# Where two pieces of elementwise work stand: the output norm of an attention layer, and the split of a block's hidden values in a mixture-of-experts loop

## The chip, the cores and the metric

One NeuronCore of one Trainium2 chip runs the whole program. The metric is the device time of one execution in microseconds. Below, PE is TensorE, DVE VectorE, ACT ScalarE, POOL GpSimd and SP the engine that issues most DMAs.

## The reference

The input `x` is (8, 256, 256): 8 sequences of 256 tokens with 256 features, 2048 tokens in all. Four pairs of layers follow each other, each pair a cross attention over a context of 77 rows (a0 to a3) and a mixture-of-experts feed-forward layer (f0 to f3), each added to `x` through a gate, `tanh(g)`. Two of the eight layers matter here.

- Attention a1 has 16 heads of 64, with normalised queries and keys, and a layer norm of its own on the output: `y = softmax(q k) v Wo`, then `(y - mean) / sqrt(var + 1e-5) * gain`, and this is added to `x`.
- Feed-forward f3 routes each token to 2 of 8 experts; an expert is `silu(x W1) * (x W3)` (256 hidden values), times `W2`. Two more experts are shared by all tokens.

The layer after a1 (f1) starts with the layer norm of `x`, which needs the mean and variance of all 2048 rows.

## The kernel before

The residual `x` stays in on-chip memory as `residual`, 16 tiles of 128 tokens by 256 features. Each layer is a block of instruction streams, one for each engine, with semaphores between them, and all engines meet between layers. The order of the instructions on each engine is written by hand.

**The attention loop** (`attend`). A loop over steps `s` runs on all engines in the same order. A batch (a sequence) takes 4 steps. In a step PE does scores of a later group (L1871), projects queries of a later batch (L1832), turns the softmax rows (L1881), weighs values (L1908), and once for each batch multiplies by `Wo` (L1918), into one PSUM bank that is "spare" (two banks in turns for five uses). DVE copies this output out (`add_output`, L2144: PSUM to `y_all`, which lies in the buffer `context_w`, and `bn_stats`, L2146, which gives the statistics of each of its 2 tiles). Then, for a1 alone (`own`), still batch by batch:

- DVE aggregates the statistics (L2150) and adds epsilon (L2152); POOL raises to the power -0.5 (`add_normed`, L2053);
- a step later DVE applies mean and scale to 2 tiles (`apply_norm`, L2172); POOL multiplies by the gain (L2056) and adds to `x` (L2060);
- two steps later DVE takes the statistics of the new `x` (`normed_statistics`, L2179).

The loop goes on for three steps past the last work of PE, for the last batch. POOL's other work in the loop is one power for each half batch (L2075), which the softmax needs.

**The expert loop of f3** (`routed_experts`). The tokens are sorted by expert into 23 blocks of 256. Float32 operands are split into a high and a low part (`_h`, `_l`), and a product is made of three matmuls. For block b PE runs `first(b + 1)` (24 matmuls, L1058), `turn(b + 2)` (4 transposes, L1078), `second(b)` (12 matmuls, L1068), in this order. ACT and DVE in the body for block b, after the change of index that the loop makes:

```python
# ACT, before                              # DVE, before
activate(b)       # silu, L1147            gated(b)          # silu * second half, L1202
take(b + 1)       # L1136, L1137           split_block(b+1)  # block_l of b + 1, L1216
round_hidden(b)   # hidden_h, L1141        low(hidden_l)     # L1216, waits for "rounded"
w1h, result, w2h  # L1174, L971, L1180     w1l, w2l          # L1216
```

`take(b + 1)` copies the transposed block out of PSUM twice (whole and rounded). `split_block(b + 1)` makes its low part, for which `first(b + 1)` waits (semaphore `block_low`). `second(b)` waits for `hidden_l` (`lowered`). For block 0 `take` and `split_block` of the next block were done ahead, and the last block has no next one, so 21 bodies hold them. In f0 and f1 (gelu, relu) the high part of the hidden values is made on DVE, and `split_block` stands behind it already.

Of the kernel before, what the change touches and what calls it, by code (L numbers as in the profile page):

```python
# [23 lines left out]
P = 128  # L24
# [837 lines left out]
def routed_experts(env, scope, n, t):  # L862
# [78 lines left out]
    def begins(b):  # L941

        return isinstance(b, int) and b == 0
# [188 lines left out]
    def scalar(act):  # L1132
# [6 lines left out]
        def round_hidden(v, q):  # L1139
            act.wait_ge(sems["hidden_out"], v + (1 + HIDDEN0))  # L1140
            nc.scalar.activation(hidden_h[q][:], hidden[q][:], ACT.Copy).then_inc(sems["rounded"], 1)  # L1141

        def activate(v, q, bias):

            if silu:
                act.wait_ge(hid_ready, v * HB + (HC + READY0))
                nc.scalar.activation(silus[q][:], hid_ps(q)[:, 0:HC, :], func).then_inc(sems["silu_out"], 1)  # L1147
                return
# [7 lines left out]
        def shared_blocks(blocks, v0):  # L1156
            for j in range(len(blocks) * shared):
                activate(v0 + j, (v0 + j) % 2, None if silu else b1s[j % shared])

        def body(b, i, s, ahead):  # L1160
            for u in range(per_expert):
# [3 lines left out]
                activate(v + U0, k % 2, None if silu else b1[k])  # L1165
                if u == 0 and not begins(b) and ahead >= 1:
                    take(b + 1, (s + 1) % 2)
                if silu:
                    round_hidden(v + U0, k % 2)
# [26 lines left out]
    def vector(dve):  # L1196
# [25 lines left out]
        def body(b, i, s, ahead):  # L1222
            for u in range(per_expert):
                v, q = b * per_expert + u, (s * per_expert + u) % 2
                if silu:
                    gated(v + U0, q)
                    if not begins(b) and ahead >= 1:
                        split_block(b + 1, (s + 1) % 2)
# [6 lines left out]
                if u == 0 and not silu and not begins(b) and ahead >= 1:  # L1235
                    split_block(b + 1, (s + 1) % 2)
# [457 lines left out]
def attend(env, scope, n, t):  # L1694
# [35 lines left out]
    if own:  # L1730
# [4 lines left out]
        sq_rows = sb("sq_rows", [P, SEQ])  # L1735
        qss = sb("qss", [P, TPB, HALF])
# [12 lines left out]
    if mask == "window":  # L1749
# [5 lines left out]
        "y_ready", "y_out", "inv_spread", "inv_out", "topped", "stats", "var_done", "rstd_done", "applied", "gained", "added")}  # L1755
# [62 lines left out]
    with nc.Block() as block:  # L1818
# [124 lines left out]
        def _(act):  # L1943
# [71 lines left out]
            for s in range(FIRST, LAST):  # L2015
# [9 lines left out]
                if scores_at(s) is not None:  # L2025
                    exps(scores_at(s))

# [21 lines left out]
        if own:  # L2049
            def add_normed(pool, b):  # L2050
                tiles = slice(b * TPB, (b + 1) * TPB)
                pool.wait_ge(sems["var_done"], b + 1)
                nc.gpsimd.tensor_tensor(env["rstd"][:, tiles], env["var"][:, tiles], env["half"][:, tiles],  # L2053
                                        ALU.pow).then_inc(sems["rstd_done"], 1)
                pool.wait_ge(sems["applied"], b + 1)
                nc.gpsimd.tensor_tensor(y_all[:, tiles, :], y_all[:, tiles, :],  # L2056
                                        t["gain"][:].unsqueeze(1).to_broadcast([P, TPB, D]), ALU.mult).then_inc(
                                            sems["gained"], 1)
                pool.wait_ge(sems["gained"], b + 1)
                nc.gpsimd.tensor_tensor(x[:, tiles, :], x[:, tiles, :], y_all[:, tiles, :], ALU.add).then_inc(  # L2060
                    sems["added"], 1)

            @block.gpsimd
            def _(pool):
# [6 lines left out]
                for h in range(2 * NBATCH):  # L2071
# [5 lines left out]
                    if h >= 5 and h % 2 == 1:  # L2077
                        add_normed(pool, (h - 5) // 2)
                for b in range(NBATCH - 2, NBATCH):
                    add_normed(pool, b)  # L2080

        @block.vector
        def _(dve):
# [55 lines left out]
            def add_output(b):  # L2139
# [3 lines left out]
                if own:  # L2143
# [3 lines left out]
                    last.then_inc(sems["y_out"], 1)  # L2147
                    dve.wait_ge(sems["y_out"], b + 1)
                    for tile in range(b * TPB, (b + 1) * TPB):
                        last = nc.vector.bn_aggr(env["mv"][:, tile, :], env["stats"][:, tile, :])  # L2150
                    step.then(last)
                    nc.vector.tensor_scalar(env["var"][:, where], env["mv"][:, where, 1], EPS, None,  # L2152
# [188 lines left out]
```

## Time and profile before

| what | value |
|---|---|
| time, three executions | 2221.68, 2231.26, 2230.45 us, median 2230.45 |
| the profiled execution | 2221.68 us, its span 2219.8 us |
| TensorE clock granted, mean | 0.905 of full |
| busy share: PE, PE weight load, DVE, ACT, POOL | 81%, 65%, 58%, 46%, 21% |
| attention loop of a1 | about 606 to 857 us |
| expert loop of f3 (23 blocks) | about 2024 to 2153 us |

How to read it: shares are means over eight layers with different limits. A line of a timeline has the start in us from the start of the span, the time that the merged instructions took, engine, source line, operation, what is written and read, and in brackets the idle time ahead of it with what released the engine. The clock is the part of TensorE's full clock that was granted in a stretch: 1.00 is 2.4 GHz and 0.50 is 1.2 GHz.

### The profile page before, as it was taken

The page shows a single profiled execution, that of the slowest core. Times are in us where ns is not written, and L with a number is a line of the kernel's source. Part 1 is how long each engine was busy: PE and PEld are TensorE (multiplying, and loading weights), DVE is VectorE, ACT ScalarE, POOL GpSimd, SP SyncE. Part 2 cuts the span into 40 slices and gives each one's busy share as a digit, 9 for nine tenths or more (in the row PEclk, how much of TensorE's full clock was granted, in tenths as well). Part 3 has the DMA queues.
Part 4 walks back from the last instruction along what each step waited for, and adds up shares of the span by engine and source line. Part 5 has one row for each costly group of instructions (what it writes and reads, how often), then busy time and mean ns, then how long its engine had stood idle before and what let it go on. Part 6 is the DMA issues. An engine that isn't in the chain of part 4 may idle for free. (4 is left out here: it accounts for less than half of the span.)

```text
span 2219.8 us, 31174 instructions
## 1 busy us (share of the span) xinstructions
PE 1795.6 (81%) x11180; PEld 1434.0 (65%) x11180; DVE 1277.3 (58%) x2211; ACT 1015.1 (46%) x1826; POOL 456.4 (21%) x379
## 2 busy tenths in 40 slices
PE   3996899938399996399999099998699759879895
PEld 2663799813277773299999048886367536558884
DVE  5784377554345553278887446765633569734653
ACT  1561477404377762167675034453233225424750
POOL 2002300234523321500000620000300223332014
PEclk9997899969799997599999599999689979979998
DMA  2005377430000003456664400000100000064753
GB/s 75 1 1 203 137 228 234 142 95 0 0 1 1 1 1 120 171 182 228 208 224 150 146 18 1 1 1 12 44 1 1 16 11 1 5 241 146 233 160 100
DMA packets 118544, 196.60 MB, mean 89 GB/s; under 512 B 24369, under 2 KB 84701, under 8 KB 117324
## 3 DMA queue, kind: packets, MB, share of 16 engines
q1 hardware_dynamic: 108922, 169.86, 23.0%
q0 software_dynamic: 9216, 25.18, 3.5%
q8 instruction: 72, 1.18, 0.2%
q14 instruction: 46, 0.38, 0.1%
q10 hardware_dynamic: 288, 0.00, 0.0%
HBM read 143.36 MB, written 51.64 MB: 88 GB/s over the span
## 5 line engine op out<-in xcount | busy, mean ns | idle before, releaser
L1058 PE MATMUL psum<-f_block_h_sb,f_w1h_sb 128*128 128x256 f32 x736 | 215.0, 292 | 28.3 <-DVE f_block_l_sb L1216 12.1
L1045 POOL DMA_INDIRECT f_w_sb<-sorted_y,f_rows x96 | 93.1, 970 | 638.4 <-DMA sorted_y<-f_result_sb 600.4
L1058 PE MATMUL psum<-f_block_l_sb,f_w1h_sb 128*128 128x256 f32 x736 | 210.9, 287 | 0.0
L1058 PE MATMUL psum<-f_block_h_sb,f_w1l_sb 128*128 128x256 f32 x736 | 210.7, 286 | 0.0
L1068 PE MATMUL psum<-f_w2h_sb,f_hidden_h_sb 128*128 128x256 f32 x644 | 187.7, 292 | 2.1 <-DVE f_hidden_l_sb L1216 1.2
L1068 PE MATMUL psum<-f_w2h_sb,f_hidden_l_sb 128*128 128x256 f32 x644 | 182.1, 283 | 0.0
L1068 PE MATMUL psum<-f_w2l_sb,f_hidden_h_sb 128*128 128x256 f32 x644 | 182.1, 283 | 0.0
L1832 PE MATMUL psum<-a_xT_sb,a_wq_sb 128*128 128x256 f32 x640 | 158.6, 393 | 16.8 <-DMA a_seen_sb<-in_seen 6.0
L1058 PEld LDWEIGHTS psum<-f_block_h_sb,f_w1h_sb 128*128 128x128 f32 x736 | 143.7, 195 | 36.9 <-issue 29.7
L1988 ACT ACTIVATE a_probsT_sb<-psum 77x1024 f32<-77x1024 f32 (+1 forms) x128 | 130.9, 1023 | 63.2 <-PE psum L1881 61.0
L1153 ACT ACTIVATE f_hidden_sb<-psum,f_b_sb 128x256 f32<-128x256 f32 x276 | 116.1, 472 | 76.2 <-PE psum L1058 76.0
L1918 PE MATMUL psum<-a_wo_sb,a_attT_sb 128*128 128x256 f32 x640 | 145.3, 382 | 3.3 <-DVE a_attT_sb L2136 1.9
L1832 PEld LDWEIGHTS psum<-a_xT_sb,a_wq_sb 128*128 128x128 f32 x640 | 120.9, 197 | 39.7 <-issue 6.7
L1058 PEld LDWEIGHTS psum<-f_block_h_sb,f_w1l_sb 128*128 128x128 f32 x736 | 143.9, 196 | 0.0
L1058 PEld LDWEIGHTS psum<-f_block_l_sb,f_w1h_sb 128*128 128x128 f32 x736 | 143.9, 196 | 0.0
L1881 PE MATMUL psum<-identity,a_probs_sb 128*77 128x128 f32 (+1 forms) x1024 | 138.3, 276 | 5.3 <-DVE a_inv_sb L2126 2.9
L1881 PEld LDWEIGHTS psum<-identity,a_probs_sb 128*77 128x77 f32 (+1 forms) x1024 | 114.9, 140 | 37.9 <-issue 15.9
L1918 PEld LDWEIGHTS psum<-a_wo_sb,a_attT_sb 128*128 128x128 f32 x640 | 120.1, 192 | 20.3 <-ACT a_attT_sb L2010 2.7
L1068 PEld LDWEIGHTS psum<-f_w2h_sb,f_hidden_h_sb 128*128 128x128 f32 x644 | 123.5, 192 | 3.1 <-DVE f_hidden_l_sb L1216 2.8
L1068 PEld LDWEIGHTS psum<-f_w2l_sb,f_hidden_h_sb 128*128 128x128 f32 x644 | 123.5, 192 | 0.0
L1068 PEld LDWEIGHTS psum<-f_w2h_sb,f_hidden_l_sb 128*128 128x128 f32 x644 | 123.3, 191 | 0.0
L1036 POOL DMA_INDIRECT sorted_x<-f_xn_all,f_rows x96 | 94.7, 986 | 120.8 <-DVE f_rows L381 92.4
(282 smaller groups left out, 4056.2 us busy)
## 6 DMA issues: line engine op xcount, KB each, us to landing
f_w_sb<-in_f_w SPq DMA_DIRECT2D x161, 512.0 KB, 5.3
sorted_x<-f_nothing_sb SPq DMA_DIRECT2D x3, 5888.0 KB, 21.3
f_block_rows_sb<-sorted_x SPq DMA_DIRECT2D x69, 256.0 KB, 2.8
sorted_y<-f_result_sb SPq DMA_DIRECT2D x69, 256.0 KB, 2.2
f_w_sb<-in_f_w SPq DMA_DIRECT2D x23, 256.0 KB, 4.0
residual<-in_x SPq DMA_DIRECT2D x1, 2048.0 KB
context_w<-in_a_wk SPq DMA_DIRECT2D x2, 1024.0 KB, 5.1
context_w<-in_a_wv SPq DMA_DIRECT2D x2, 1024.0 KB, 7.7
```

The lines of the kernel that those rows point to most:

```text
L1036: nc.gpsimd.indirect_dma_start(xs, bass.IndirectOffsetOnAxis(ap=t["rows"][:, j:j + 1], axis=0), t["xn_all"][:, j % TILES, :], None).then_i ...
L1045: nc.gpsimd.indirect_dma_start(gathered[j % RING], None, ys, bass.IndirectOffsetOnAxis(ap=t["rows"][:, col:col + 1], axis=0)).then_inc(sem ...
L1058: last = nc.tensor.matmul(hid_ps(q)[:, m, :], w, rhs, start=(j == 0), stop=(j == len(parts) - 1))
L1068: last = nc.tensor.matmul(y_ps[h], v, w, start=(begin and j == 0), stop=(end and j == len(parts) - 1))
L1153: nc.scalar.activation(hidden[q][:, m, :], hid_ps(q)[:, m, :], func, bias=bias[:, 0, m:m + 1]).then_inc(sems["hidden_out"], 1)
L1832: last = nc.tensor.matmul(bank[:, s * SEQ:(s + 1) * SEQ], w[:, k, c * P:(c + 1) * P], xT[:, k, b * SEQ:(b + 1) * SEQ], start=(k == 0), sto ...
L1881: last = nc.tensor.transpose(psum[0:keys, 4 + part, h * P:(h + 1) * P], probs[g % 2][:, 4 * part + h, :], ident[:])
L1918: last = nc.tensor.matmul(bank[:, tile * D:(tile + 1) * D], attT[:, c, tile * P:(tile + 1) * P], wo[:, c, :], start=(c == 0), stop=(c == N ...
L1988: nc.scalar.activation(probsT[h % 2][:, :, tile * P:(tile + 1) * P].rearrange("p (a h) k -> p a h k", a=2), psum[0:keys, 4:6, :].rearrange ...
```

## The change

Two parts, independent of each other.

1. In f3's expert loop ACT rounds the hidden values of block b right behind the silu, ahead of `take(b + 1)`, and DVE makes `hidden_l` of block b ahead of `split_block(b + 1)`. No instruction is added or removed. The code of f0 and f1 issues what it did.
2. In a1 the output norm leaves the loop. In the loop DVE only copies the output and takes its statistics. Behind the loop DVE aggregates all 16 tiles, POOL raises all to the power at once, DVE makes `shift_by = -mean * rstd`, ACT applies scale and shift to 16 tiles, POOL multiplies by the gain in four groups of 4 tiles, and DVE adds each group to `x` and takes its statistics.

```diff
@@ routed_experts, scalar
-        def round_hidden(v, q):
-            act.wait_ge(sems["hidden_out"], v + (1 + HIDDEN0))
-            nc.scalar.activation(hidden_h[q][:], hidden[q][:], ACT.Copy).then_inc(sems["rounded"], 1)
-
-        def activate(v, q, bias):
+        def activate(v, q, bias, split):
             if silu:
                 act.wait_ge(hid_ready, v * HB + (HC + READY0))
                 nc.scalar.activation(silus[q][:], hid_ps(q)[:, 0:HC, :], func).then_inc(sems["silu_out"], 1)
+                if split:
+                    act.wait_ge(sems["hidden_out"], v + (1 + HIDDEN0))
+                    nc.scalar.activation(hidden_h[q][:], hidden[q][:], ACT.Copy).then_inc(sems["rounded"], 1)
                 return
...
-                activate(v + U0, k % 2, None if silu else b1[k])
+                activate(v + U0, k % 2, None if silu else b1[k], True)
                 if u == 0 and not begins(b) and ahead >= 1:
                     take(b + 1, (s + 1) % 2)
-                if silu:
-                    round_hidden(v + U0, k % 2)
@@ routed_experts, vector
                 if silu:
                     gated(v + U0, q)
-                    if not begins(b) and ahead >= 1:
-                        split_block(b + 1, (s + 1) % 2)
                     dve.wait_ge(sems["rounded"], v + 1)
...
                 low(hidden_l[q], hidden[q], hidden_h[q], "lowered")
-                if u == 0 and not silu and not begins(b) and ahead >= 1:
+                if u == 0 and not begins(b) and ahead >= 1:
                     split_block(b + 1, (s + 1) % 2)
@@ attend, scalar, behind the loop
+            if own:
+                act.wait_ge(sems["shift_done"], 1)
+                for q in range(QUADS):
+                    for tile in range(4 * q, 4 * q + 4):
+                        last = nc.scalar.activation(y_all[:, tile, :], y_all[:, tile, :], ACT.Identity,
+                                                    scale=env["rstd"][:, tile:tile + 1],
+                                                    bias=shift_by[:, tile:tile + 1])
+                    last.then_inc(sems["applied"], 1)
@@ attend, gpsimd
-            def add_normed(pool, b):
...
-                    if h >= 5 and h % 2 == 1:
-                        add_normed(pool, (h - 5) // 2)
-                for b in range(NBATCH - 2, NBATCH):
-                    add_normed(pool, b)
+                pool.wait_ge(sems["var_done"], 1)
+                nc.gpsimd.tensor_tensor(env["rstd"][:], env["var"][:], env["half"][:], ALU.pow).then_inc(
+                    sems["rstd_done"], 1)
+                for q in range(QUADS):
+                    tiles = slice(4 * q, 4 * q + 4)
+                    pool.wait_ge(sems["applied"], q + 1)
+                    nc.gpsimd.tensor_tensor(y_all[:, tiles, :], y_all[:, tiles, :],
+                                            t["gain"][:].unsqueeze(1).to_broadcast([P, 4, D]), ALU.mult).then_inc(
+                                                sems["gained"], 1)
@@ attend, vector
-                    last.then_inc(sems["y_out"], 1)
-                    dve.wait_ge(sems["y_out"], b + 1)
-                    for tile in range(b * TPB, (b + 1) * TPB):
-                        last = nc.vector.bn_aggr(env["mv"][:, tile, :], env["stats"][:, tile, :])
-                    step.then(last)
-                    nc.vector.tensor_scalar(env["var"][:, where], env["mv"][:, where, 1], EPS, None,
-                                            ALU.add).then_inc(sems["var_done"], 1)
-                    return
...
-            for s in range(FIRST, LAST + 3):
+            for s in range(FIRST, LAST + 1):
...
-                if own and output_at(s - 2) is not None:
-                    apply_norm(output_at(s - 2))
-                if own and output_at(s - 4) is not None:
-                    normed_statistics(output_at(s - 4))
...
+            if own:
+                dve.wait_ge(sems["y_out"], NBATCH)
+                emit_statistics(nc, dve, y_all, env, sems["stats"], sems["var_done"], ready=True)
+                dve.wait_ge(sems["rstd_done"], 1)
+                nc.vector.scalar_tensor_tensor(shift_by[:], env["mv"][:, :, 0], -1.0, env["rstd"][:], ALU.mult,
+                                               ALU.mult).then_inc(sems["shift_done"], 1)
+                for q in range(QUADS):
+                    tiles = slice(4 * q, 4 * q + 4)
+                    dve.wait_ge(sems["gained"], q + 1)
+                    nc.vector.tensor_tensor(x[:, tiles, :], x[:, tiles, :], y_all[:, tiles, :], ALU.add).then_inc(
+                        sems["added"], 1)
+                    dve.wait_ge(sems["added"], q + 1)
+                    for tile in range(4 * q, 4 * q + 4):
+                        nc.vector.bn_stats(env["stats"][:, tile, :], x[:, tile, :])
```

## Rows read from the trace of the kernel before

**Rows 1.** Waits in 2030 to 2150 us: who for whom, total us, times, longest

```profile
PE psum L1058 <- DVE f_block_l_sb L1216: 7.5, 12, 0.7
PE psum L1058 <- issue: 4.8, 9, 0.7
```

**Rows 2.** Timeline of PE in f3's expert loop

```profile
2033.52 0.36 PE L1058 MATMUL psum<-f_block_h_sb,f_w1h_sb 128*128 128x256 f32 x1 [0.69 <-issue]
...
2078.19 0.38 PE L1058 MATMUL psum<-f_block_h_sb,f_w1h_sb 128*128 128x256 f32 x1 [0.66 <-DVE f_block_l_sb L1216]
...
2144.97 0.36 PE L1058 MATMUL psum<-f_block_h_sb,f_w1h_sb 128*128 128x256 f32 x1 [0.51 <-issue]
```

**Rows 3.** Timeline of DVE in f3's expert loop

```profile
2032.14 0.68 DVE L1202 TENSOR_TENSOR f_hidden_sb<-f_silus_sb,psum 128x512 f32<-128x512 f32 x1
2032.73 0.69 DVE L1216 TENSOR_TENSOR f_block_l_sb<-f_block_T_sb,f_block_h_sb 128x512 fp32r<-128x512 f32 x1
...
2075.70 0.69 DVE L1202 TENSOR_TENSOR f_hidden_sb<-f_silus_sb,psum 128x512 f32<-128x512 f32 x1 [0.70 <-PE psum L1058]
2077.26 0.69 DVE L1216 TENSOR_TENSOR f_block_l_sb<-f_block_T_sb,f_block_h_sb 128x512 fp32r<-128x512 f32 x1 [0.86 <-ACT f_block_h_sb L1137]
2077.86 0.69 DVE L1216 TENSOR_TENSOR f_hidden_l_sb<-f_hidden_sb,f_hidden_h_sb 128x512 fp32r<-128x512 f32 x1
```

**Rows 4.** Timeline of ACT in f3's expert loop

```profile
2032.85 0.63 ACT L1141 ACTIVATE f_hidden_h_sb<-f_hidden_sb 128x512 fp32r<-128x512 f32 x1 [0.33 <-DVE f_hidden_sb L1202]
...
2076.14 0.60 ACT L1136 ACTIVATE f_block_T_sb<-psum 128x512 f32<-128x512 f32 x1 [1.28 <-PE psum L1078]
2076.63 0.59 ACT L1137 ACTIVATE f_block_h_sb<-psum 128x512 fp32r<-128x512 f32 x1
2077.11 0.63 ACT L1141 ACTIVATE f_hidden_h_sb<-f_hidden_sb 128x512 fp32r<-128x512 f32 x1
```

**Rows 5.** PE behind a gap late in f3, and the windows view of that stretch (PE, PEld, DVE, ACT, POOL busy, then clock)

```profile
2172.14 1.99 PE L1068 MATMUL psum<-f_w2s_sb,f_hidden_sb 128*128 128x256 f32 x8 [2.51 <-DVE f_hidden_sb L1202]
...
2160.00:2180.00 20.00, 17.49 (x81) 15.09 (x80) 6.43 (x13) 1.79 (x3) 11.75 (x13) 1.00 0.30 87
```

**Rows 6.** Timeline of PE in a1's loop

```profile
794.74 0.44 PE L1850 MATMUL psum<-identity,a_sq_rows_sb 128*128 128x128 f32 x2 [0.70 <-ACT a_sq_rows_sb L1996]
...
812.55 1.08 PE L1908 MATMUL psum<-a_probsT_sb,a_values_sb 78*64 78x256 f32 x8 [0.71 <-DVE a_qss_sb L2196]
...
834.44 1.07 PE L1881 MATMUL psum<-identity,a_probs_sb 128*78 128x128 f32 x8 [0.97 <-DVE a_probs_sb L2129]
```

**Rows 7.** Timeline of DVE from the end of a1 into f1

```profile
850.02 0.75 DVE L2146 BATCH_NORM_STATS2 stats<-psum 128x6 f32<-128x256 f32 x2
...
855.53 0.75 DVE L2179 BATCH_NORM_STATS2 stats<-residual 128x6 f32<-128x256 f32 x2 [2.71 <-POOL residual L2060]
857.60 1.17 DVE L222 BATCH_NORM_AGGREGATE mv<-stats 128x2 f32<-128x6 f32 x16 [1.31 <-PEq L120]
858.80 0.17 DVE L225 TENSOR_SCALAR var<-mv 128x16 f32<-128x16 f32 x1
```

**Rows 8.** Timeline of POOL at the start of f1

```profile
859.05 2.91 POOL L394 TENSOR_TENSOR rstd<-var,half 128x16 f32<-128x16 f32 x1 [3.55 <-DVE var L225]
```

**Rows 9.** Groups by line and shape: busy us, mean ns, idle before

```profile
L1531 ACT ACTIVATE a_xT_sb<-psum,a_ln_in_sb 128x256 f32<-128x256 f32 x16 | 7.4, 560 | 0.0
...
L728 POOL TENSOR_TENSOR f_w1l_sb<-f_w1raw_sb,f_w1h_sb 128x1024 fp32r<-128x1024 f32 x2 | 4.7, 2345 | 0.2
...
L1216 DVE TENSOR_TENSOR f_w2l_sb<-f_w_sb,f_w2h_sb 128x1024 fp32r<-128x1024 f32 x69 | 84.3, 1222 | 9.2 <-ACT f_w2h_sb L1180 9.0
```

**Rows 10.** Timeline of f2's start: DVE and POOL at the same time

```profile
1565.46 1.94 POOL L723 TENSOR_TENSOR f_w1h_sb<-f_w1raw_sb,zero 128x1024 fp32r<-128x1024 f32 x1
1565.57 2.38 DVE L412 TENSOR_TENSOR f_xl<-f_stage_sb,f_xh 128x512 fp32r<-128x512 f32 x1
...
1567.36 2.34 POOL L725 TENSOR_TENSOR f_w2h_sb<-f_w2raw_sb,zero 128x1024 fp32r<-128x1024 f32 x1
```

More of the change, by code:

```diff
@@ L1157, in shared_blocks @@
             for j in range(len(blocks) * shared):
-                activate(v0 + j, (v0 + j) % 2, None if silu else b1s[j % shared])
+                activate(v0 + j, (v0 + j) % 2, None if silu else b1s[j % shared], False)
         def body(b, i, s, ahead):
@@ L1735, in attend @@
         sq_rows = sb("sq_rows", [P, SEQ])
+        shift_by = sb("shift_by", [P, TILES])
         qss = sb("qss", [P, TPB, HALF])
@@ L1754, in attend @@
         "scored", "s_free", "chain", "shift", "exped", "probs", "turned", "pt_out", "multiplied", "att_out",
-        "y_ready", "y_out", "inv_spread", "inv_out", "topped", "stats", "var_done", "rstd_done", "applied", "gained", "added")}
+        "y_ready", "y_out", "inv_spread", "inv_out", "topped", "stats", "var_done", "rstd_done", "shift_done", "applied", "gained", "added")}
+    QUADS = TILES // 4
     NQ = (2 if rope else 1) * max(1, NC // 2)
@@ L2049, in attend @@
         if own:
-            def add_normed(pool, b):
[L2051 to L2061, printed above, removed]
             @block.gpsimd
@@ L2165, in statistics @@
                 dve.wait_ge(sems["y_out"], b + 1)
-                for tile in range(b * TPB, (b + 1) * TPB):
-                    nc.vector.bn_stats(env["stats"][:, tile, :], x[:, tile, :])
-            def apply_norm(b):
-                dve.wait_ge(sems["rstd_done"], b + 1)
-                for tile in range(b * TPB, (b + 1) * TPB):
-                    last = nc.vector.tensor_scalar(y_all[:, tile, :], y_all[:, tile, :], env["mv"][:, tile, 0:1],
-                                                   env["rstd"][:, tile:tile + 1], ALU.subtract, ALU.mult)
-                last.then_inc(sems["applied"], 1)
-            def normed_statistics(b):
-                dve.wait_ge(sems["added"], b + 1)
                 for tile in range(b * TPB, (b + 1) * TPB):
```

## Prediction

> **What bounds the kernel now.** I read the page first (PE 81% busy, with stretches far below that), then the two stretches that the change touches, since the two parts share nothing.
>
> *f3's expert loop.* The waits there [rows 1] show PE held 21 times ahead of `first`, 12 put down to `block_l` and 9 to "issue". The timeline says that the two labels are one thing: each of the 21 bodies has one gap of 0.51 to 0.69 us ahead of its first L1058 matmul [rows 2], and `block_l` has ended shortly before it (2077.26 + 0.69 = 2077.95 against 2078.19, [rows 2, 3]). From the first to the last of them it is (2144.97 - 2033.52) / 20 = 5.57 us a block. PE waits for `block_l` of the next block in every round, and never for `hidden_l`: that of this round ends at 2077.86 + 0.69 = 2078.55 [rows 3], when PE has only begun 24 matmuls which stand ahead of `second`. The closed chain is `first`, `turn`, two copies on ACT (L1136 at 2076.14, L1137 at 2076.63), `block_l` at 2077.26, next `first` [rows 3, 4]. ACT begins it 1.28 us idle: it waits for PE's transposes, not for its own queue.
>
> *a1.* In the steady loop PE stops once for each batch, 0.70 us ahead of L1850, for ACT's copy of the squares [rows 6]; ACT has been running exponentials without a pause there, and DVE doesn't stand in that chain. Only near the end, where no query projections fill PE, does it wait for DVE (0.71 and 0.97 us, [rows 6]). Behind the last matmul the chain is serial: `bn_stats` of the last output ends at 850.02 + 0.75 = 850.77, the last statistics of `x` at 855.53 + 0.75 = 856.28, and 1.31 us later f1 begins its aggregate [rows 7]. So 5.5 us are exposed today, for one batch of eight; the other seven are under PE.
>
> **The change part by part.**
>
> *Part 1, f3.* Nothing is added; the order moves. In the usual body `hidden` ends at 2075.70 + 0.69 = 2076.39 [rows 3]. ACT's rounding follows a finished `hidden` by 0.03 us (2032.14 + 0.68 = 2032.82, then 2032.85, [rows 3, 4]), so it would start at 2076.42. ACT's back-to-back starts for this size are 0.48 and 0.49 us apart (2076.14, 2076.63, 2077.11, [rows 4]); with 0.5 the copy L1136 starts at 2076.92 instead of 2076.14. That is 0.78 us later: 0.28 us waiting for DVE, 0.50 us of the rounding. The second copy, `block_l` and `first` follow by the same steps as now, so the chain gets 0.8 us longer. DVE doesn't add to it: `hidden_l` would run from 2077.08 to 2077.77, before the second copy ends at 2077.41 + 0.59 = 2078.00. In the first such body `hidden` is late and the copies had run ahead of the rounding: now rounding at 2032.85, copies at 2033.35 and 2033.84, end 2034.43, `block_l` at 2034.46 instead of 2032.73, 1.7 us later. Sum: 20 x 0.8 + 1.7 = **+17.7 us**, a period of 6.37 us. What moves earlier, `hidden_l`, has nobody waiting. What is late next: ACT's L1174 and DVE's `w1l`, by 0.3 and 0.8 us, both for a block one round on; the row loads of SP follow `turn`, which follows PE. Behind the loop nothing is hidden: the gathers and the rest shift with it. Bounds: 0.7 us a block if DVE's start under ACT were overlapped, 0.9 if each hand-over costs 0.05 more: +16 to +20.
>
> PE's idle stretch grows from 0.6 to 1.4 us a block. The clock: behind a gap of 2.51 us late in f3 the granted clock stays 1.00, 2.4 GHz, over the 20 us around it [rows 5], so I take no loss of clock.
>
> *Part 2, a1, in the loop.* The loop loses, for each batch, two aggregates and an epsilon on DVE, the apply, the later statistics, and POOL's three instructions. In steady state that lay beside PE, and the 0.70 us stop is ACT's: worth 0. Near the end DVE's aggregates stood ahead of what PE waited for; they are about 0.36 us (two of 1.17 / 16 us by L222 plus fixed time, plus 0.17, [rows 7]) and count twice: -0.7. Bounds 0 and -1.7, the two DVE gaps of rows 6 whole.
>
> *Part 2, behind the loop*, from 850.77. Sixteen aggregates 1.17 and epsilon 0.17 [rows 7], with 0.04 between: 852.2. POOL's power of 16 columns 2.91 [rows 8], 0.08 ahead of it: 855.2. `shift_by`, 16 columns, 0.17 like the epsilon: 855.4. ACT: the nearest row is L1531, scale and bias by partition, 560 ns alone and 7.4 / 16 = 0.46 in a row [rows 9]; four take 3 x 0.46 + 0.56 = 1.94: 857.4. ACT then delivers a group each 1.85 us, faster than POOL takes them. POOL's multiply of 128x1024 is 2.35 (L728, [rows 9]); DVE's add of 128x1024 is 1.22 (L1216, [rows 9]); four `bn_stats` are 1.5 (two take 0.75, [rows 7]). If the two engines don't disturb each other: four multiplies end at 857.4 + 9.4 = 866.8, add 868.05, statistics 869.6. That is +13.3 against 856.28.
>
> But they do. In f2 a DVE subtraction of 128x512 with two on-chip inputs took 2.38 us beside a POOL instruction, and ended 0.55 us after it (1567.95 against 1567.40), where alone it takes near half of the 1.22 of the double size; the next POOL instruction took 2.34 instead of 1.94, 0.40 more [rows 9, 10]. So such a DVE instruction waits until POOL's running one has ended, and POOL's next waits for DVE. Each add here finds a multiply just begun, as POOL has its next group ready. Played through, with POOL set back by about 1.0 per add (0.40 for 512 elements): multiply 0 to 859.75, multiply 1 to 862.1, add 0 to 863.3, multiply 2 to 865.45, add 1 (statistics of group 0 ended 864.8, so it waits) to 866.65, multiply 3 to 868.8, add 2 to 870.0, statistics to 871.5, add 3 to 872.75, statistics to 874.3: **+18.0**. I take this, as the row is the same kind of pair.
>
> The Trainium skill ("SBUF — State Buffer", section "Who interferes with whom") states the same lock and names its conditions: a DVE instruction with two SBUF inputs contends with a GpSimd instruction that reads SBUF, one with a single SBUF input doesn't. By that the adds wait and the statistics don't, which gives 18.0; without the lock it would be 13.3.
>
> *Sum.* 17.7 - 0.7 + 18.0 = 35.0 us. The profiled execution took 2221.7, so 2256.7. It is the lowest of three, 8.8 below the median; the other two stand together near 2231. A median should compare with a median: 2230.45 + 35 = 2265. I forecast 2264.
>
> **The rivals** (from the median, 2230.5).
>
> 1. *DVE's adds aren't blocked by POOL.* The tail is 13.3: 2260. For it: the pair in rows 10 has other shapes. Against it: the kind of operands is the same. It decides whether add 0 lasts 1.2 or 3.4 us. Chance 0.17.
> 2. *The new order in f3 costs nothing*: something else sets the round, so that 0.8 us vanish in slack, for instance if `hidden` comes earlier than ACT's transposes do. 2230.5 + 17.3 = 2248. Against it: in rows 2 to 4 the chain closes with 0.1 to 0.2 us between its members. Chance 0.05.
> 3. *The other side: not slower.* What PE needs earliest in f3 is `hidden_l`; made first, it closes the gap ahead of `first` too, 7.5 + 4.8 = 12.3 us in all [rows 1]. It decides if PE's gap sits ahead of L1068; then 2230.5 - 12.3 + 17.3 = 2235.5, within 0.5%. Against it: all 21 gaps sit ahead of L1058. Chance 0.03.
> 4. *TensorE's clock falls in f3's gaps* to 1.2 GHz. Of 5.57 us a block PE works about 5.0 (the gap of 0.6 taken off), and 24 of its 36 float matmuls are `first`'s, on the chain: half speed costs 5.0 x 24 / 36 = 3.3 us a block, 2265 + 21 x 3.3 = 2334. Against it: rows 5. It decides if the granted clock of 2040 to 2160 us falls below 1.00. Chance 0.03.
>
> **How the numbers follow.** My forecast has 0.72. A change of 0.5% is 11 us, about what a measurement of this kernel can tell from none; the three times before span 0.43%. The range takes the likeliest and rival 1, the bounds of each part (16 to 20; -1.7 to 0; 13.3 to 19), and the 9 us by which the times before differ: low 2221.7 + 28 = 2250, high 2231 + 39 + some for the statistics being blocked too = 2274. Faster by 0.5%: both parts must be misread in the same direction, 0.02. Within 0.5%: rival 3 or a like fault in both parts, 0.05. Slower: 0.93, since either part alone is above 11 us.
>
> **What the profile would show.** In f3 about 6.4 us between the first L1058 matmuls of two blocks, idle near 1.4 us ahead of each, L1141 ahead of L1136, and clock 1.00. In a1's steady loop still the 0.70 us stop at L1850 and the same distance between one batch's L1918 and the next; behind the last L1918 a tail of some 25 us to f1's aggregate, with POOL's four multiplies at 2.4 to 3.4 us and DVE's first add near 3.4 us. The prediction is wrong if adds take 1.2 us beside the multiplies, if f3's period stays under 6 us, or if a1's distance from batch to batch changes by more than 0.3 us.

## The result: 34 us slower

| | before | after |
|---|---|---|
| median | 2226.06 us (4 runs, 2221.37 to 2231.26) | 2260.4 us (4 runs, 2257.33 to 2266.86) |
| ratio | | 1.0155, 95% interval 1.0129 to 1.0182: +34.3 us |
| profiled execution, span | 2221.68, 2219.8 us | 2266.9, 2265.1 us |
| TensorE clock, mean | 0.905 | 0.897 |

Forecast were +35 us and 2264 us. The profiled execution of after, 2266.90 us, is none of the four in the table; it is the highest of nine on record (2257.06 to 2266.90), and that of before is one of the lowest, so their spans differ by 45.3 us. Some 8 us of that lie in stages that the change doesn't touch and that no other kernel below repeats, so I compare stage by stage, not span by span. All times compared here are of executions in the fast state; one of 2356.41 us of before and one of 5072.51 us of the kernel with four row buffers, both in the slow state, are left out.

The scatter that remains goes with TensorE's clock. Of 17 executions of before that were timed together the fastest took 2219.30 us at a mean granted clock of 0.905, and the slowest 2235.58 us at 0.898.

**f3.** PE's timeline in the expert loop of after, the counterpart of [rows 2]:

```profile
2061.41 0.55 PE L1058 MATMUL psum<-f_block_h_sb,f_w1h_sb 128*128 128x256 f32 x1 [2.57 <-issue]
...
2095.72 0.38 PE L1058 MATMUL psum<-f_block_h_sb,f_w1h_sb 128*128 128x256 f32 x1 [1.46 <-DVE f_block_l_sb L1213]
...
2102.18 0.38 PE L1058 MATMUL psum<-f_block_h_sb,f_w1h_sb 128*128 128x256 f32 x1 [1.46 <-DVE f_block_l_sb L1213]
```

The idle time ahead of `first` is now 1.35 to 1.46 us in nearly all blocks (2.57 in the first usual body, 0.96 in the one behind it) instead of 0.51 to 0.69, and the period is 2102.18 - 2095.72 = 6.46 us here, about 6.4 over the loop. DVE of the same round (L1199 is the gating, L1213 the low parts), answering to [rows 3]:

```profile
2098.89 0.69 DVE L1199 TENSOR_TENSOR f_hidden_sb<-f_silus_sb,psum 128x512 f32<-128x512 f32 x1 [1.34 <-PE psum L1058]
2100.28 0.69 DVE L1213 TENSOR_TENSOR f_hidden_l_sb<-f_hidden_sb,f_hidden_h_sb 128x512 fp32r<-128x512 f32 x1 [0.70 <-ACT f_hidden_h_sb L1146]
2101.25 0.69 DVE L1213 TENSOR_TENSOR f_block_l_sb<-f_block_T_sb,f_block_h_sb 128x512 fp32r<-128x512 f32 x1 [0.28 <-ACT f_block_h_sb L1137]
```

And ACT, answering to [rows 4], where L1146 is now the rounding:

```profile
2099.61 0.63 ACT L1146 ACTIVATE f_hidden_h_sb<-f_hidden_sb 128x512 fp32r<-128x512 f32 x1 [1.56 <-DVE f_hidden_sb L1199]
2100.15 0.58 ACT L1136 ACTIVATE f_block_T_sb<-psum 128x512 f32<-128x512 f32 x1
2100.63 0.59 ACT L1137 ACTIVATE f_block_h_sb<-psum 128x512 fp32r<-128x512 f32 x1
```

Read the three together. ACT's idle time ahead of its first instruction is put down to DVE's `hidden`, no longer to PE's transposes: the rounding starts 0.03 us behind `hidden` (2099.58), the first copy 0.54 later. `hidden_l` waits for the rounding only and is over before `block_l` can begin, so nothing of DVE's new order shows in this round; `block_l` ends at 2101.94 and PE goes on at 2102.18.

**a1.** DVE behind the last matmul of after, answering to [rows 7]:

```profile
851.55 0.75 DVE L2144 BATCH_NORM_STATS2 stats<-psum 128x6 f32<-128x256 f32 x2
852.34 1.17 DVE L222 BATCH_NORM_AGGREGATE mv<-stats 128x2 f32<-128x6 f32 x16
853.54 0.17 DVE L225 TENSOR_SCALAR var<-mv 128x16 f32<-128x16 f32 x1
856.73 0.18 DVE L2199 SCALAR_TENSOR_TENSOR a_shift_by_sb<-mv,rstd 128x16 f32<-128x16 f32 x1 [3.01 <-POOL rstd L2071]
861.47 3.35 DVE L2204 TENSOR_TENSOR residual<-residual,context_w 128x1024 f32<-128x1024 f32 x1 [4.56 <-POOL context_w L2076]
864.85 1.41 DVE L2208 BATCH_NORM_STATS2 stats<-residual 128x6 f32<-128x256 f32 x4
866.18 1.93 DVE L2204 TENSOR_TENSOR residual<-residual,context_w 128x1024 f32<-128x1024 f32 x1
868.14 1.41 DVE L2208 BATCH_NORM_STATS2 stats<-residual 128x6 f32<-128x256 f32 x4
869.46 1.93 DVE L2204 TENSOR_TENSOR residual<-residual,context_w 128x1024 f32<-128x1024 f32 x1
871.42 1.41 DVE L2208 BATCH_NORM_STATS2 stats<-residual 128x6 f32<-128x256 f32 x4
872.75 1.21 DVE L2204 TENSOR_TENSOR residual<-residual,context_w 128x1024 f32<-128x1024 f32 x1
873.99 1.41 DVE L2208 BATCH_NORM_STATS2 stats<-residual 128x6 f32<-128x256 f32 x4
876.71 1.17 DVE L222 BATCH_NORM_AGGREGATE mv<-stats 128x2 f32<-128x6 f32 x16 [1.31 <-PEq L120]
```

POOL in the same stretch:

```profile
853.79 2.90 POOL L2071 TENSOR_TENSOR rstd<-var,half 128x16 f32<-128x16 f32 x1 [36.29 <-DVE var L225]
859.09 11.22 POOL L2076 TENSOR_TENSOR context_w<-context_w,a_gain_sb 128x1024 f32<-128x1024 f32 x4 [2.40 <-ACT context_w L2029]
```

From the end of the last `bn_stats` of the output (852.30) to the end of the last statistics of `x` (875.40) it is 23.1 us; before it was 856.28 - 850.77 = 5.5 [rows 7]. The difference is +17.6. Of the four adds, all of one size, the first takes 3.35 us, two take 1.93, and the last, with no multiply beside it, 1.21. The four multiplies, which POOL's row shows merged, take 2.34, 2.35, 3.33 and 3.32 us in turn: only the third and the fourth start while an add is under way.

In the loop of a1, PE's timeline of after, answering to [rows 6]:

```profile
797.26 0.44 PE L1848 MATMUL psum<-identity,a_sq_rows_sb 128*128 128x128 f32 x2 [0.70 <-ACT a_sq_rows_sb L1994]
...
814.58 0.44 PE L1906 MATMUL psum<-a_probsT_sb,a_values_sb 78*64 78x256 f32 x2 [0.22 <-DVE a_qss_sb L2174]
...
835.97 0.31 PE L1879 MATMUL psum<-identity,a_probs_sb 128*78 128x128 f32 x1 [0.48 <-DVE a_probs_sb L2127]
```

The steady stop for ACT is the same 0.70 us. The stops, one for each batch, stand 28.6 us apart in both kernels. The two stops for DVE near the end went from 0.71 and 0.97 to 0.22 and 0.48: 0.98 us less. A third one for DVE, 0.53 us ahead of the transposes of the softmax rows, stayed as it was. PE's idle time in the whole loop went from 12.92 to 11.94 us, so nothing else in it moved.

### The profile page after: what moved, and what is told of

Same layout as the page of the kernel before. It is cut to its first block and busy times, and to the rows that moved or that the text cites. A ratio compares the mean times of both kernels' runs of the same rounds, so it can differ in the third digit from the quotient of the medians.

```text
span 2265.1 us, 31153 instructions
## 1 busy us (share of the span) xinstructions
PE 1806.0 (80%) x11180; PEld 1441.0 (64%) x11180; DVE 1277.3 (56%) x2193; ACT 1022.9 (45%) x1842; POOL 444.4 (20%) x360
## 5 line engine op out<-in xcount | busy, mean ns | idle before, releaser
L1058 PE MATMUL psum<-f_block_h_sb,f_w1h_sb 128*128 128x256 f32 x736 | 216.1, 294 | 46.4 <-DVE f_block_l_sb L1213 21.9
L1058 PE MATMUL psum<-f_block_l_sb,f_w1h_sb 128*128 128x256 f32 x736 | 211.9, 288 | 0.0
L1058 PE MATMUL psum<-f_block_h_sb,f_w1l_sb 128*128 128x256 f32 x736 | 211.8, 288 | 0.0
L1058 PEld LDWEIGHTS psum<-f_block_h_sb,f_w1h_sb 128*128 128x128 f32 x736 | 144.8, 197 | 55.1 <-issue 47.9
L1058 PEld LDWEIGHTS psum<-f_block_l_sb,f_w1h_sb 128*128 128x128 f32 x736 | 145.0, 197 | 0.0
L1058 PEld LDWEIGHTS psum<-f_block_h_sb,f_w1l_sb 128*128 128x128 f32 x736 | 144.9, 197 | 0.0
L1879 PEld LDWEIGHTS psum<-identity,a_probs_sb 128*77 128x77 f32 (+1 forms) x1024 | 115.6, 141 | 39.1 <-issue 15.8
L1916 PEld LDWEIGHTS psum<-a_wo_sb,a_attT_sb 128*128 128x128 f32 x640 | 121.4, 194 | 20.8 <-ACT a_attT_sb L2008 2.7
```

Of the source, the lines that this page charges most:

```text
L1058: last = nc.tensor.matmul(hid_ps(q)[:, m, :], w, rhs, start=(j == 0), stop=(j == len(parts) - 1))
L1879: last = nc.tensor.transpose(psum[0:keys, 4 + part, h * P:(h + 1) * P], probs[g % 2][:, 4 * part + h, :], ident[:])
L1916: last = nc.tensor.matmul(bank[:, tile * D:(tile + 1) * D], attT[:, c, tile * P:(tile + 1) * P], wo[:, c, :], start=(c == 0), stop=(c == N ...
```

## The experiments

Line numbers of the experiments are those of before where no line above them was added or taken away. The diffs are cut to what matters; `...` marks a cut.

### Part 1 alone

```diff
@@ scalar, body
                 activate(v + U0, k % 2, None if silu else b1[k])
-                if u == 0 and not begins(b) and ahead >= 1:
-                    take(b + 1, (s + 1) % 2)
                 if silu:
                     round_hidden(v + U0, k % 2)
+                if u == 0 and not begins(b) and ahead >= 1:
+                    take(b + 1, (s + 1) % 2)
@@ vector, body
                     gated(v + U0, q)
-                    if not begins(b) and ahead >= 1:
-                        split_block(b + 1, (s + 1) % 2)
                     dve.wait_ge(sems["rounded"], v + 1)
...
-                if u == 0 and not silu and not begins(b) and ahead >= 1:
+                if u == 0 and not begins(b) and ahead >= 1:
                     split_block(b + 1, (s + 1) % 2)
```

> The kernel before with the first part of the change alone (f3's order on ACT and DVE). My theory, two costs that add: +17.7 us by the forecast; by the profile of the changed kernel 6.40 us a block instead of 5.58, and some 2 us more where TensorE's clock falls once early in the loop, so +18 to +21. Rival, one half alone carries nearly all of the 34 us: under +8 or over +28. In the profile: gaps of about 1.4 us ahead of L1058.

Measured: 2247.9 us against 2225.53, ratio 1.0107 (1.0082 to 1.0133), or +22.4 us. From the first to the last block's first matmul the loop takes 141.15 us against 121.46, which is +19.7. It divides into +1.75 in the interval from block 0 to the first usual body (forecast 1.7), 19 intervals of 6.403 instead of 5.576 us (+15.7), and one interval, the second body's, of 7.74 instead of 5.50. That one has something of its own. PE's timeline there:

```profile
2037.38 0.55 PE L1058 MATMUL psum<-f_block_h_sb,f_w1h_sb 128*128 128x256 f32 x1 [2.45 <-issue]
```

The windows view of the 3 us behind it (PE, PEld, DVE, ACT, POOL busy, then the clock, DMA share, GB/s):

```profile
2037.00:2040.00 3.00, 2.62 (x12) 2.65 (x13) 2.11 (x3) 1.51 (x3) 0.00 (x0) 0.51 0.35 107
```

and the same microseconds of before:

```profile
2037.00:2040.00 3.00, 2.48 (x21) 2.31 (x20) 2.02 (x4) 2.90 (x5) 0.00 (x0) 1.00 0.84 255
```

Behind one gap of 2.45 us the granted clock fell to 0.51, which is 1.2 GHz, for a few us: matmuls take 0.41 us there in place of 0.28. Of that interval's +2.24 the usual 0.83 is the order's, so 1.4 us is the clock's. No later gap of this kernel does it: they are 1.46 us at most and the clock beside them is 1.00.

In the profile of after the low clock lasted twice as long. Behind the gap of 2.57 us it stood at 0.50 from about 2060.7 to 2067.6 us, as the next stretch still shows,

```profile
2064.00:2067.00 3.00, 3.00 (x16) 3.00 (x16) 0.04 (x1) 0.60 (x1) 0.00 (x0) 0.50 0.81 248
```

and the interval took 8.70 us, of which 8.70 - 5.50 - 0.83 = 2.4 us are the clock's.

### Part 1, one engine at a time

Only ACT's order:

```diff
@@ scalar, body
-                if u == 0 and not begins(b) and ahead >= 1:
-                    take(b + 1, (s + 1) % 2)
                 if silu:
                     round_hidden(v + U0, k % 2)
+                if u == 0 and not begins(b) and ahead >= 1:
+                    take(b + 1, (s + 1) % 2)
```

> The kernel before, f3 with the new order on ACT alone (rounding ahead of the two copies), DVE as before (block_l ahead of hidden_l). My theory: the chain runs through ACT's queue, block_l starts when the second copy ends in both orders of DVE, so the same as with both: 6.4 us a block, +18 to +21 us. Rival, DVE's order is what costs: near 0.

Measured: 2252.94 us, ratio 1.0138 (1.01 to 1.0176). The interval overlaps that of part 1 alone, and f3's loop takes 141.14 us in the profile against 141.15. So ACT's order is the whole cost of part 1 in the loop, and DVE's order adds nothing to it.

Only DVE's order:

```diff
@@ vector, body
                     gated(v + U0, q)
-                    if not begins(b) and ahead >= 1:
-                        split_block(b + 1, (s + 1) % 2)
                     dve.wait_ge(sems["rounded"], v + 1)
...
-                if u == 0 and not silu and not begins(b) and ahead >= 1:
+                if u == 0 and not begins(b) and ahead >= 1:
                     split_block(b + 1, (s + 1) % 2)
```

> The kernel before, f3 with the new order on DVE alone (hidden_l ahead of block_l), ACT as before (copies ahead of the rounding). My theory: block_l now waits for rounding and hidden_l behind the copies, 2077.77 + 0.61 = 2078.38 instead of 2077.26, 1.1 us a block, so it is worse than the whole change: 6.7 us a block, 20 x 1.12 + 1.4 = +24 us. Rival, only ACT's order costs: near 0. Rival, the halves add up: under +5.

Measured: 2255.46 us, ratio 1.0149 (1.0116 to 1.0181); the loop takes 146.76 us, +25.3. DVE's timeline of one round:

```profile
2091.22 0.69 DVE L1202 TENSOR_TENSOR f_hidden_sb<-f_silus_sb,psum 128x512 f32<-128x512 f32 x1 [1.56 <-PE psum L1058]
2093.29 0.69 DVE L1216 TENSOR_TENSOR f_hidden_l_sb<-f_hidden_sb,f_hidden_h_sb 128x512 fp32r<-128x512 f32 x1 [1.39 <-ACT f_hidden_h_sb L1141]
2093.90 0.68 DVE L1216 TENSOR_TENSOR f_block_l_sb<-f_block_T_sb,f_block_h_sb 128x512 fp32r<-128x512 f32 x1
```

Here the rounding still stands behind both copies on ACT, so DVE idles 1.39 us for it with `block_l` queued behind. The 19 later rounds take 6.70 us on average. Part of the 25.3 us is the clock's again: behind the first usual body's gap, here 2.06 us, it fell to 0.50 for 3.4 us, and that interval took 8.12 us. Each order changed alone costs; DVE's does only because ACT's wasn't changed with it.

### Part 2 alone, and without its overlap

The first kernel has part 2 of the diff and f3 as before. In the second, DVE's adds wait until POOL has done all four multiplies:

```diff
@@ attend, vector, behind the loop
                 for q in range(QUADS):
                     tiles = slice(4 * q, 4 * q + 4)
-                    dve.wait_ge(sems["gained"], q + 1)
+                    dve.wait_ge(sems["gained"], QUADS)
```

> The kernel before with the second part alone (a1's output norm behind the loop). My theory: +17.3 us (a tail 18.0 longer, 0.7 to 1.0 given back at the end of the loop). The rival, adds that POOL doesn't block, has +12.6. In the profile: first DVE add of 128x1024 near 3.35 us, f1's first aggregate about 25.8 us behind the end of the last L1918 output copy.

> The kernel with a1's norm behind the loop, but DVE's first add waits for all four multiplies of POOL. My theory (a DVE add of two on-chip inputs and a POOL instruction block each other): multiplies 2.36 us each, 9.4 in all instead of 11.2, adds 1.21 each, and the tail ends 9.4 + 4 x 2.6 + 0.1 = 19.9 us after the first multiply began instead of 16.3, so +3.6 us. Rival, large adds take 3.35 and 1.93 us for another reason: they keep these durations.

Measured: part 2 alone 2245.55 us, ratio 1.009 (1.0057 to 1.0122), or +20.0 us. The stage a1, from its context norm to the statistics for f1, takes 372.99 us against 356.64 and 358.10 in two profiles of before (+15 to +16; over nine profiles with the old a1 it ranges from 356.64 to 359.22), and its add and multiply rows repeat those of after. With the adds last (2246.01 us in one execution) POOL and DVE show:

```profile
857.88 9.25 POOL L2081 TENSOR_TENSOR context_w<-context_w,a_gain_sb 128x1024 f32<-128x1024 f32 x4 [2.39 <-ACT context_w L2034]
```

```profile
867.16 1.22 DVE L2209 TENSOR_TENSOR residual<-residual,context_w 128x1024 f32<-128x1024 f32 x1 [11.47 <-POOL context_w L2081]
```

All four multiplies now take 2.35 us and all four adds 1.21 to 1.22. The same instructions were slower when they ran side by side, on both engines, so they hold each other up. Yet from the first multiply's start to the last statistics' end it is 19.6 us instead of 16.3 (+3.3, expected +3.6): here a blocked overlap is still 3.3 us better than none. The blocking explains the size of the tail, not its existence; with every instruction at its undisturbed length the forecast's own sum gave +13.3.

### before, once more

No edit: the kernel before, for the drift between profiles of one program.

> The kernel before, unchanged, profiled once more: how far a second profile of one program stands from the first, stage by stage. If the drift outside the changed stretches (2.5 us ahead of a1's loop, 7.4 us between f1 and f3) is the run's and not the change's, this profile differs from the first by a like amount, 2220 to 2231 us in all; if it is the change's, this one agrees within 2 us in each stage.

Measured: 2222.24 us. Stages, each from one layer's statistics to the next's, differ by up to 2.2 us from the first profile, f3's loop by 0.02 us (121.48 against 121.46). So f3's differences can be read to 0.1 us, and a1's to some 2 us. The larger drift of after didn't come back: from f1's first aggregate to f3's it takes 1088.52 us, before 1081.19, before once more 1079.13 and part 2 alone 1081.20. So no kernel shows it as an effect of the change, and this profile doesn't show it as mere scatter either. The mean granted clock of that stretch was 0.892 in after, against 0.896 and 0.898 in the two of before.

### The other lever in f3: the transposes first

The closed chain of the prediction begins with `turn`, which stands behind the 24 matmuls of `first`. Put ahead of them:

```diff
@@ tensor, body
             for u in range(per_expert):
+                if u == per_expert - 1 and ahead >= 2:
+                    turn(b + 2, *later(i, s, 2))
                 if u + 1 < per_expert:
                     first(b, i, s, u + 1)
                 elif ahead:
                     first(b + 1, *later(i, s, 1), 0)
-                if u == per_expert - 1 and ahead >= 2:
-                    turn(b + 2, *later(i, s, 2))
```

> The kernel before, with turn(b + 2) ahead of first(b + 1) on PE. My theory of the loop in f3 (PE waits for the chain transposes, two copies, block_l): the copies then run under first, block_l starts when DVE is done with hidden (3.8 us into the round), and PE itself becomes the bound: about 4.9 us a block instead of 5.57, -14 us, and 0 to -6 more in f0, so 2206 to 2214 where before is 2226. Rival, the loads of weights or the split of the weights set the round: 5.4 us or more, within 4 us of before.

The second kernel has this and part 1 together:

> The same, with the new order of f3 (rounding ahead of the copies on ACT, hidden_l ahead of block_l on DVE). My theory: the changed order's chain runs first, hidden, rounding, two copies, block_l, first, and doesn't hold turn, so moving turn gains nothing in f3: still 6.3 to 6.5 us a block, and against the run with turn first alone +30 us or more. Rival, the copies follow the transposes in either order: it falls to 5.7 or less.

Measured: 2218.99 us against 2226.22, ratio 0.9964 (0.9949 to 0.9979), or -7.2 us, half of what was expected. The gaps ahead of `first` are gone in f3 (one of 0.22 us is left) and the round takes 5.2 us on average, but PE's timeline shows another wait:

```profile
2079.34 0.66 PE L1078 MATMUL psum<-identity,f_block_rows_sb 128*128 128x128 f32 x4 [0.50 <-DMA f_block_rows_sb<-sorted_x]
```

Taken earlier, the transposes meet rows that haven't arrived: nine rounds wait 4.8 us in all for them. f0, which has the same code on PE, gained nothing, for there `block_l` stands behind `hidden_l` on DVE. With part 1 on top the gain is gone (2246.86 us in one execution; PE idles mostly 1.33 to 1.45 us ahead of `first`, and a round takes 6.4 us), as expected: once the rounding stands ahead of the copies, the chain runs over `hidden`, and how early the transposes are doesn't matter.

### Four buffers for the rows, and f0's order on DVE

```diff
@@ routed_experts
-    block_rows = [sb(f"block_rows{s}", [P, BT, D]) for s in range(2)]
+    ROWS = 4 if per_expert == 1 and silu else 2
+    block_rows = [sb(f"block_rows{s}", [P, BT, D]) for s in range(ROWS)]
...
@@ sync, body
+            if ROWS == 4 and ahead >= 4:
+                sp.wait_ge(sems["turned"], b + 1)
+                rows(b + 4, s)
...
```

> turn_first, and in the last MoE stage (f3) four buffers for a block's rows in place of two, so that a block's rows are fetched four blocks ahead. If the transfer of the rows is what bounds f3 once the turn stands first (in turn_first's profile 10 rounds wait 5.3 us in all for the rows), those waits go and f3's rounds fall from 5.22 us to about 4.95, so some 5 us less than turn_first, about 2214. Rival: the DMA queues as a whole are what is full (weights and rows share them), then the wait moves from the rows to the weights and the time stays at turn_first's 2219.

```diff
@@ vector, body, on top of the former
                     nc.vector.tensor_copy(hidden_h[q][:], hidden[q][:]).then_inc(sems["rounded"], 1)
+                    if per_expert == 1 and not begins(b) and ahead >= 1:
+                        split_block(b + 1, (s + 1) % 2)
                     dve.wait_ge(sems["rounded"], v + 1)
...
-                if u == 0 and not silu and not begins(b) and ahead >= 1:
+                if u == 0 and per_expert > 1 and not begins(b) and ahead >= 1:
```

> turn_first_rows4, and in the first MoE stage (f0) DVE takes the remainder of the next block ahead of the remainder of the hidden layer, the order that f3 has already. In turn_first's profile TensorE waits 0.30 to 0.41 us ahead of each first product of f0 for the block's remainder, which stands behind the hidden layer's on DVE. If that is the price, f0's rounds become up to 0.4 us shorter, so up to 8 us less than turn_first_rows4. Rival: the hidden layer's remainder is then late for the second products, and f0 takes as long or up to 0.69 us a round longer, as f3_dve_order's rounds did the other way about.

> The kernel before, and only in the first MoE stage (f0) DVE takes the remainder of the next block ahead of the remainder of the hidden layer (1.22 us there). It is the opposite of what the change does in f3. If the remainder of the block closes f0's loop by itself, f0's rounds fall from 6.67 to 6.86 us to about 6.2 without the turn being moved, some 11 us less. Rival: as f0's transposes still stand behind the first products, ACT's copies wait for them and bind in place of DVE; then f0's rounds stay above 6.6 us and the time stays within 3 us of before's, and both moves are needed together.

Measured, against 2230.9 us of before: with four buffers 2211.54 us, ratio 0.99 (0.9865 to 0.9935), or -19 us; with f0's order too 2195.8 us, ratio 0.9843 (0.9814 to 0.9872), or -35 us. f0's order alone, without the other two edits: 2213.37 against 2227.88, ratio 0.9934 (0.9902 to 0.9965), or -14.5 us. f3's round is now 4.75 us, and nothing in it is left to hide; the windows view of the best kernel in f3:

```profile
2040.00:2060.00 20.00, 20.00 (x171) 20.00 (x170) 15.98 (x22) 17.64 (x31) 0.00 (x0) 1.00 0.83 271
```

PE is busy for all 20 us, against 15.72 of 20 in after:

```profile
2080.00:2100.00 20.00, 15.72 (x129) 15.13 (x128) 11.99 (x16) 12.84 (x22) 0.00 (x0) 1.00 0.64 202
```

The rival that the queues as a whole are full fell: the same bytes now come in rounds of 4.75 us instead of 5.2. In f0 with its own order alone (DVE's timeline):

```profile
338.05 0.69 DVE L1232 CAST f_hidden_h_sb<-f_hidden_sb 128x1024 fp32r<-128x1024 f32 x1 [0.95 <-ACT f_hidden_sb L1153]
339.03 0.69 DVE L1216 TENSOR_TENSOR f_block_l_sb<-f_block_T_sb,f_block_h_sb 128x512 fp32r<-128x512 f32 x1 [0.28 <-ACT f_block_h_sb L1137]
339.64 1.22 DVE L1216 TENSOR_TENSOR f_hidden_l_sb<-f_hidden_sb,f_hidden_h_sb 128x1024 fp32r<-128x1024 f32 x1
```

its rounds take 6.19 us instead of 6.67 to 6.86, with the transposes where they were. My rival, that both moves are needed together, is wrong in f0. It also went beyond the 8 us that I had bounded from the idle times of 0.30 to 0.41 us ahead of `first`: from the first to the last block f0's loop takes 136.5 us instead of 148.5 in the best kernel's profile (135.8 with f0's order alone), and a round is shorter by up to 0.66 us. The idle time in brackets isn't the whole of a wait. PE's timeline of before,

```profile
307.31 0.28 PE L1068 MATMUL psum<-f_w2h_sb,f_hidden_l_sb 128*128 128x256 f32 x1
308.01 0.38 PE L1058 MATMUL psum<-f_block_h_sb,f_w1h_sb 128*128 128x256 f32 x1 [0.42 <-DVE f_block_l_sb L1216]
308.23 0.28 PE L1058 MATMUL psum<-f_block_l_sb,f_w1h_sb 128*128 128x256 f32 x1
```

and with f0's order alone:

```profile
309.22 0.28 PE L1068 MATMUL psum<-f_w2h_sb,f_hidden_l_sb 128*128 128x256 f32 x1
309.34 0.28 PE L1058 MATMUL psum<-f_block_h_sb,f_w1h_sb 128*128 128x256 f32 x1
309.46 0.28 PE L1058 MATMUL psum<-f_block_l_sb,f_w1h_sb 128*128 128x256 f32 x1
```

Without a wait each matmul starts 0.12 us behind the one before it. With it the starts are 0.70 and 0.22 us apart, 0.68 us more in all, which is the 0.66 us of the round. A gap of 1.3 us in f0's first usual body went too. This is the change of this case the other way about: in f0 the block's remainder stood behind the hidden layer's on DVE, the place where DVE's order alone had put it in f3.

## Why the prediction came out right, and the step that missed

Point by point:

- *f3's chain.* Forecast +0.8 us a block, a period of 6.37 and 1.7 us in the first body. Measured +0.826, 6.40 and 1.75. That DVE's order adds nothing on top of ACT's is shown by the kernel with ACT's order alone, whose loop is as long as that with both.
- *The clock in f3.* This step missed. I took no loss, since a gap of 2.51 us late in f3 left the clock at 1.00 [rows 5]. In after and with part 1 alone one gap at the loop's start (2.57 and 2.45 us) was followed by 1.2 GHz, worth 2.4 us in after and 1.4 us with part 1 alone. Rival 4 was thus true for one block of 21 and false for the rest. The failed reading is that of [rows 5]: one gap was taken for all. The trace of before had the opposite 13 us later. Behind a gap of the same length in the same stage the clock fell, and the same eight matmuls took 3.60 us instead of 1.99:

```profile
2185.27 3.60 PE L1068 MATMUL psum<-f_w2s_sb,f_hidden_sb 128*128 128x256 f32 x8 [2.51 <-DVE f_hidden_sb L1202]
...
2185.00:2188.00 3.00, 2.73 (x7) 2.19 (x8) 0.81 (x2) 0.00 (x0) 2.39 (x3) 0.53 0.42 119
```

The loop costs 19.7 us with part 1 alone and 20.8 in after's profile (142.28 against 121.46), where my sum was 17.7 and my bound 20. The order's 0.83 us a block and the first body give 1.75 + 20 x 0.83 = 18.3, and the clock is nearly all of the rest. In device time part 1 measured +22.4, with an interval of +18 to +30.
- *a1's loop.* Forecast -0.7 (0 to -1.7, from two stops for DVE; there were three) and the 0.70 us stop unchanged. Measured -0.98, 0.49 for each of two batches where I had 0.36, and 0.70.
- *a1's tail.* Forecast +18.0, measured +17.6. The forecast had each step's time: aggregate and epsilon 1.4, the power 2.9, ACT's first group 1.9, the first add 3.4 and the tail's end 23.5 us behind the last `bn_stats`. Measured 3.35 for the first add and 23.1 us for the whole. Single steps were off by less than 0.2 us and partly cancelled: ACT took 0.585 us a tile in a row, some 0.49 apart, where I had 0.46; the middle adds lasted 1.93 with the wait in them. Counted from the end of the last `bn_stats`, the first three adds end at 12.5, 15.8 and 19.1 us, where the forecast's play had 12.5, 15.9 and 19.2. By a1's stage it is +15 to +16 net, by part 2 alone +20.0 with an interval of +13 to +27.
- *Rival 1*, adds that aren't blocked (13.3), is refuted by the rows 3.35, 1.93 and 1.21 and by the kernel with the adds last. By the rule of the Trainium skill that the prediction cites ("SBUF — State Buffer", "Who interferes with whom") the statistics, with one SBUF input and in none of the modes that use both ports, run free: the trace agrees, 1.41 us for four of them in all four groups, the first two groups beside a multiply and the last two not. The prediction left the words on the modes out, and a row in the last section speaks against one SBUF input being enough by itself.
- *Rival 2*, slack in f3, and *rival 3*, `hidden_l` as what PE waits for, are refuted by the gaps of 1.35 to 1.46 us, all ahead of L1058: they grew, and they didn't move.
- *The sum.* 17.7 - 0.7 + 18.0 = 35.0 stands against a measured +34.3 (28.7 to 40.5 by the interval). From parts measured alone it is 22.4 + 20.0 = 42.4, each uncertain by 6 to 7 us; from loop and stage in the profiles 19.7 + 15 to 17 = 35 to 37. The intervals are far wider than the 0.7 us between forecast and result, and the missed clock, the tail and the loop of a1 erred in opposite directions, so an agreement this close is in part luck; the size of each part is what the rows bear out.

One difference looks larger than it is: part 1 with ACT's order alone measured +27.4, with both orders +22.4, though their loops are equal to 0.01 us. The intervals overlap, and the clock tells the executions apart: with ACT's order alone two took 2246.16 and 2247.12 us at a mean granted clock of 0.902 and 0.901, like the 2245.07 to 2250.54 us at 0.900 to 0.902 of the kernel with both, and the other two 2258.76 and 2260.93 us at 0.896 and 0.895. What makes the clock fall more often in one execution than in another stays open.

## What to carry to other kernels

Where an engine's queue serves two consumers, put first what the bounding engine waits for next. Here that was the next block's remainder and the copies that it is made of, not the split of the hidden values. The place of the gap (all ahead of `first`) tells which it is, and the same test found 14.5 us in f0. When a wait disappears, read what is late next: the transposes gave 7.2 us until the rows bound, and four row buffers were needed to reach a round without idle time. Work that lies under matmuls for seven of eight batches was free there: gathered into fewer and larger instructions behind the loop, it made the tail 17.6 us longer and gave 1.0 us back in the loop.

## What the chip showed that I hadn't expected

- The length of a gap didn't decide whether the clock fell. In f3, gaps of 2.06, 2.45, 2.46, 2.57 and 2.79 us in the expert loops of five profiles were followed by 0.50, for 3.4 us or, in after, for 6.8 us; one of 1.97 us was not. Behind the expert loop of before, two gaps of 2.51 us stand 13 us apart, and the clock fell behind the second alone. The windows view of after behind its gap of 2.57 us:

```profile
2061.00:2064.00 3.00, 2.59 (x12) 2.62 (x13) 2.13 (x3) 1.54 (x3) 0.00 (x0) 0.50 0.33 107
```

- A DVE add of 128x1024 with two on-chip inputs took 1.21 us alone, and 1.93 or 3.35 beside POOL's multiply, which itself grew from 2.35 to 3.33 us. The first add lasts as long as a whole multiply (2.34) and an undisturbed add together, less 0.2; the later ones wait about 0.7 us.
- A DVE instruction with a single on-chip tensor input was slow beside POOL too, in f2 of before:

```profile
1563.22 2.42 DVE L406 TENSOR_SCALAR f_xn_sb<-residual,mv,rstd 128x256 f32<-128x256 f32 x1
```

It started 0.10 us behind POOL's L730 (1563.12, 2.39 us) and ended 0.13 us behind it. In the other layers the same shape takes 0.41 us in all of 48 cases. `bn_stats` of the same shape wasn't slowed in a1, so the number of inputs alone doesn't settle it. No experiment here took the two apart.
